# Two of thirty gathered columns per router block picked out of an on-chip table instead

## The chip, the cores and the metric

The kernel runs on one core of one Trainium2 chip. The metric is the device time of one launch in microseconds; the figure for the kernel before is the median of three runs. One further execution was recorded by the hardware profiler, and all rows below are from that one.

## The reference, cut to what matters

A message-passing layer is followed by a mixture of four experts whose router is a graph attention over 131,072 edges (plus one self loop per node). For each edge the router needs a row of its source node, 24 numbers: 16 features `h` (4 heads by 4 experts), 4 source scores and 4 destination scores.

```python
x = x + _L0_gnn_ref(_layernorm(x), stack([src, dst]), W, b)      # 6250 x 256, 200000 edges
# router and experts on 6250 tokens (loops = one edge per node)
h = (x_flat @ W_gat).reshape(M, HEADS, NUM_EXPERTS)
e = leaky_relu(a_src[src] + a_dst[dst], negative_slope=0.2)
ee = exp(e - segment_max(e, dst)[dst])
denom = segment_sum(ee, dst)
agg = segment_sum(h[src] * (ee / denom[dst])[:, :, None], dst) + b_gat
scores = layernorm(agg, ln_gamma, ln_beta).mean over heads
topk_s, topk_i = top_k(scores, 2);  w = softmax(topk_s)
for ei in range(4):
    g = where(topk_i == ei, w, 0).sum(-1)
    out = out + g * (gelu(x @ W1[ei] + b1[ei]) @ W2[ei] + b2[ei])
```

## The kernel before

The program has three stages. First the edges of the first layer are sorted and their rows gathered and summed with one-hot matrix products. Then comes the stage of the change, the router and the experts together. Last, sums are collected per node, the gates computed and the expert outputs weighed and stored.

In the middle stage the sorted edges and markers, 128 x 1073, stand in SBUF, 128 partitions with 1073 columns each. They are cut into 36 blocks of 30 columns (`GW`; the last block has 23). A row of 24 numbers per entry is fetched from `tab_d` in HBM, into one of three slots of `edge_ring` (`GG` = 3), by one indirect DMA per column, issued by GpSimd (`gather_block`, L707). So a column is 128 rows of 96 bytes. The same table, 128 partitions x 50 x 24 numbers, also stands in SBUF as `table`.

DVE takes a block when its gathers have landed (`router_block`, L1583 to L1631): scans for the scores and the running maximum, then it waits for ScalarE's Exp (L902, semaphore `block_exp`), then twenty scans for the running sums (L1628), and SyncE stores the block (L598). GpSimd may refill a slot when the block that used it is stored (`block_stored`) and DVE has copied its list of indices (`slot_ready`), so GpSimd can be up to two blocks ahead of DVE.

Beside it, TensorE and ScalarE work through the experts in `expert_chunk`: 12 chunks of 512 tokens (and a short one first), four experts `e` in each. An expert is four products with W1 (L1084) with a Gelu behind each (L893), and four groups of products with W2 (L1093, L1094) with one copy of the output behind them (L898). Behind experts 0, 1 and 2 ScalarE runs the Exp of one router block, so one chunk goes with three blocks, and expert 3 is passed with no block. TensorE's banks 0 to 3 are used by the experts, banks 4 to 7 are free in this stage.

Every fp32 product is two instructions of TensorE in the trace.

## Time and profile before

| | |
|---|---|
| median of 3 runs | 3685.77 us (3684.28 to 3686.68) |
| profiled execution, its own time | 3684.18 us |
| its span in the trace | 3682.4 us |
| first and last gather of the router | 2187.9 us, 3535.1 us |
| router gathers, count | 1073 |
| GpSimd busy, share of the span | 72% |
| DVE, TensorE, ScalarE busy | 56%, 68%, 39% |
| granted TensorE clock, mean | 0.847 of full speed |

The span is the time between the first and the last instruction; the profiled execution took 1.8 us more than its span. Shares of busy time are means over all three stages, and the stage between 2187.9 and 3535.1 us is the one that the change touches. In rows of the timeline, `[27.27 <-DMA ...]` is the idle time ahead of an instruction and what ended it.

### The profile page before, as it was taken

The page shows a single profiled execution, that of the slowest core. Times are in us where ns is not written, and L with a number is a line of the kernel's source. Part 1 is how long each engine was busy: PE and PEld are TensorE (multiplying, and loading weights), DVE is VectorE, ACT ScalarE, POOL GpSimd, SP SyncE. Part 2 cuts the span into 40 slices and gives each one's busy share as a digit, 9 for nine tenths or more (in the row PEclk, how much of TensorE's full clock was granted, in tenths as well). Part 3 has the DMA queues.
Part 4 walks back from the last instruction along what each step waited for, and adds up shares of the span by engine and source line. Part 5 has one row for each costly group of instructions (what it writes and reads, how often), then busy time and mean ns, then how long its engine had stood idle before and what let it go on. Part 6 is the DMA issues. An engine that isn't in the chain of part 4 may idle for free.

```text
span 3682.4 us, 50262 instructions
## 1 busy us (share of the span) xinstructions
PE 2496.6 (68%) x8581; PEld 1541.0 (42%) x8581; DVE 2058.2 (56%) x5644; ACT 1424.8 (39%) x4241; POOL 2636.3 (72%) x2760
## 2 busy tenths in 40 slices
PE   3777767776767766667666668776557676576746
PEld 2444444454444444444444445443334333343425
DVE  8868788877776777777767653323222222323246
ACT  4357666654444444444444313222122221222214
POOL 3467777777777777777777767777777777777761
PEclk8878999888888888888888868998888888898978
DMA  5134444444444444444444442222212222222236
GB/s 160 45 105 116 116 115 114 115 110 115 116 116 116 116 115 116 116 116 116 115 115 115 125 121 74 50 47 41 45 35 45 46 45 41 40 45 41 50 127 251
DMA packets 183449, 346.81 MB, mean 94 GB/s; under 512 B 50076, under 2 KB 115813, under 8 KB 183248
## 3 DMA queue, kind: packets, MB, share of 16 engines
q0 software_dynamic: 111008, 238.19, 26.9%
q1 hardware_dynamic: 70976, 105.23, 8.0%
q8 instruction: 78, 1.28, 0.1%
q14 instruction: 123, 1.01, 0.1%
q10 hardware_dynamic: 1264, 1.11, 0.1%
HBM read 284.17 MB, written 60.17 MB: 94 GB/s over the span
## 4 chain that ended last, share of the span: by engine, by line
POOL 39%; DMA 23%; issue 18%; DVE 7%; PE 7%; SPq 4%; ACT 1%; DVEq 0%; POOLq 0%; ACTq 0%
POOL big L707 28%; DMA gathered<-h_d,big 22%; POOL gathered L692 10%; PE ps L1046 4%; SPq L540 4%; POOL big L724 1%; DVE big L1469 1%; PE ps L967 1%; ACT junk L768 1%; DVE big L1158 1%; DVE big L1159 1%; DVE big L1198 1%; PE ps L989 0%; DVE big L1188 0%; DVE big L1742 0%
## 5 line engine op out<-in xcount | busy, mean ns | idle before, releaser
L692 POOL DMA_INDIRECT gathered<-h_d,big x1564 | 1485.3, 950 | 493.3 <-issue 279.4
L1046 PE MATMUL ps<-gathered,mid 128*128 x3512 | 1275.5, 499 | 572.3 <-SPq L537 336.5
L707 POOL DMA_INDIRECT big<-tab_d,big x1073 | 1021.4, 952 | 327.0 <-issue 327.0
L1046 PEld LDWEIGHTS ps<-gathered,mid 128*128 128x128 f32 x3512 | 723.5, 228 | 942.2 <-issue 813.1
L1084 PE MATMUL ps<-late,weights 128*128 128x512 f32 (+1 forms) x832 | 411.0, 645 | 390.2 <-ACT gathered L893 383.4
L1469 DVE TENSOR_TENSOR big<-big,ps 128x280 f32 x878 | 387.7, 442 | 373.0 <-PE ps L1046 357.8
L757 ACT ACTIVATE ps<-big 128x576 f32<-128x576 f32 (+3 forms) x342 | 222.2, 650 | 668.7 <-DVEq L1509 606.4
L1598 DVE COPY big<-flags 128x30 int32 x33 | 6.4, 192 | 797.0 <-DMA big<-tab_d,big 797.0
L1446 DVE SCALAR_TENSOR_TENSOR mid<-ps,big,step_rows 128x256 f32<-128x256 f32 x878 | 415.1, 473 | 37.9 <-DVE big L1159 22.8
L1084 PEld LDWEIGHTS ps<-late,weights 128*128 128x128 f32 x832 | 166.9, 216 | 610.5 <-ACT gathered L893 413.8
L1093 PE MATMUL ps<-weights,gathered 128*128 128x256 f32 x1568 | 391.1, 392 | 39.1 <-ACT gathered L893 39.1
L849 ACT ACTIVATE oh_lo<-digit_axis,big 128x128 bf16<-128x128 f32 x1024 | 395.4, 386 | 0.0
L848 ACT ACTIVATE oh_hi<-digit_axis,big 128x64 bf16<-128x64 f32 x1024 | 341.1, 333 | 31.9 <-PE ps L1052 31.8
L1093 PEld LDWEIGHTS ps<-weights,gathered 128*128 128x128 f32 x1568 | 282.3, 190 | 158.2 <-ACT gathered L893 80.3
L1455 DVE BATCH_NORM_STATS2 big<-big x580 | 247.8, 427 | 103.4 <-DVE big L1159 32.0
L1158 DVE TENSOR_TENSOR big<-big,ps 128x576 f32<-128x576 f32 (+3 forms) x342 | 249.8, 730 | 12.7 <-ACT ps L757 12.0
L1159 DVE TENSOR_TENSOR big<-big,ps 128x576 f32<-128x576 f32 (+3 forms) x342 | 249.6, 730 | 0.0
L898 ACT ACTIVATE mid<-ps 128x1024 f32<-128x1024 f32 (+1 forms) x52 | 50.6, 974 | 510.0 <-PE ps L1094 510.0
L893 ACT ACTIVATE gathered<-ps,b1s 128x512 f32<-128x512 f32 (+1 forms) x208 | 133.9, 661 | 196.5 <-PE ps L1084 195.6
L843 ACT ACTIVATE step_rows<-big 128x2 f32 x878 | 165.3, 190 | 68.6 <-DVE mid L1446 43.5
L1052 PE MATMUL ps<-oh_hi,oh_lo 128*128 128x64 bf16 x1024 | 171.5, 205 | 0.0
L1052 PEld LDWEIGHTS ps<-oh_hi,oh_lo 128*128 128x128 bf16 x1024 | 112.2, 110 | 93.3 <-issue 11.9
(307 smaller groups left out, 1935.6 us busy)
## 6 DMA issues: line engine op xcount, KB each, us to landing
gathered<-h_d,big POOLq DMA_INDIRECT x1564, 2.8
y_d<-mid SPq DMA_DIRECT2D x48, 512.0 KB, 2.8
big<-tab_d,big POOLq DMA_INDIRECT x1073, 2.4
sums_d<-big SPq DMA_DIRECT2D x35, 360.0 KB, 2.3
weights<-y_d SPq DMA_DIRECT2D x12, 1024.0 KB, 9.5
h_d<-gathered SPq DMA_DIRECT2D x25, 280.0 KB, 2.2
xT_d<-gathered SPq DMA_DIRECT2D x25, 256.0 KB
big<-in_x SPq DMA_DIRECT2D x3, 2048.0 KB, 10.2
```

The source lines that it names most:

```text
L692: nc.gpsimd.indirect_dma_start(gathered[:, n % RING, t, :], None, h_d[:, :], bass.IndirectOffsetOnAxis(ap=tile_cols[c][:, at:at + 1], axis ...
L707: nc.gpsimd.indirect_dma_start(edge_ring[:, g, q, :], None, tab_d[:, :], bass.IndirectOffsetOnAxis(ap=gat_slot[:, g, q:q + 1], axis=0)).th ...
L848: nc.scalar.activation(oh_hi[:, q % HQ, :], digit_axis[:, 0:64], ACT.Sign, bias=dig_hi[:, q:q + 1])
L849: nc.scalar.activation(oh_lo[:, q % HQ, :], digit_axis[:, :], ACT.Sign, bias=dig_lo[:, q:q + 1]).then_inc(digit_ready, 1)
L1046: last = nc.tensor.matmul(ps_step[k % PRING], onehot[:, k % RING, t, :], flat[:, bass.ds(slot + t * DX, DX)], start=(t == 0), stop=(t == W ...
L1052: nc.tensor.matmul(ps_hist, oh_lo[:, q % HQ, :], oh_hi[:, q % HQ, :], start=False, stop=False).then_inc(digit_done, 1)
L1084: last = nc.tensor.matmul(bank(f % 2)[:, 0:T], w1s[:, e, k, f * P:(f + 1) * P], xc[:, 0:tiles, k * P:(k + 1) * P], start=(k == 0), stop=(k ...
L1093: nc.tensor.matmul(y, hidden[:, e % 2, f, n * P:(n + 1) * P], w2s[:, e, f, :], start=(f == 0), stop=False)
L1158: V.tensor_tensor(tlo, lo, hi, ALU.min)
L1159: last = V.tensor_tensor(thi, lo, hi, ALU.max)
L1446: V.scalar_tensor_tensor(out=onehot[:, k % RING, :, :], in0=ps_iota.unsqueeze(1).to_broadcast([P, WIN, P]), scalar=block_base[:, k:k + 1], ...
L1469: V.tensor_tensor(nodes[:, bass.ds(col, DX)], nodes[:, bass.ds(col, DX)], ps_step[k % PRING], ALU.add).then_inc(step_added, 1)
```

## The change

In 34 of the 36 blocks (all but the first and the last) the last two columns (`PICKS` = 2) are no longer gathered. GpSimd issues 28 gathers for such a block instead of 30. The two columns are made on chip, for block k+1 while block k is in work, in steps:

1. DVE compares `iota_c` with the low seven bits of the indices, once per column (`low_hot`, 128x128).
2. TensorE transposes both into bank 7, and ScalarE copies them to SBUF (`low_hot_t`, 128x256).
3. TensorE multiplies `low_hot_t` with the whole table (`pick`, 1200 columns in three products, banks 4 to 6). In each partition this gives all 50 rows whose low digit is the wanted one.
4. DVE masks these with the high digit (`choose`, 128x1200 from PSUM) and sums over the 50 (`tensor_reduce`) to 24 numbers.
5. DVE copies both columns into the block's slot at the block's start (128x48).

Steps 3 and 4 run once for each column, and there is one set of PSUM banks for both, so the second product waits for the first choice. Column 0 is picked between the second and third group of W2 products of expert e and chosen by DVE behind the inputs of the Exp in block k. Column 1 is picked behind the second W1 product of the next expert and chosen at the start of block k+1, ahead of the wait for its gathers. For the third block of a chunk the next expert with a pick is expert 0 of the next chunk. The lists of low and high digits are copied once, in `route_flags` (35 x 2 numbers each).

```diff
@@ layout
-        junk = sb("junk", [P, RAW_W[1]], BF16)
+        scratch = sb("scratch", [P, 64 * HQ // 2 + P * HQ // 2 + (RAW_W[1] + 1) // 2])
+        products = scratch[:, 0:NBP * ROW].rearrange("p (n f) -> p n f", f=ROW)
+        picked_rows = scratch[:, NBP * ROW:NBP * ROW + PICKS * ROW].rearrange("p (m f) -> p m f", f=ROW)
+        low_hot = step_iota[:, 0:PICKS * P].rearrange("p (m c) -> p m c", m=PICKS)
+        low_hot_t = step_iota[:, PICKS * P:2 * PICKS * P].rearrange("p (m c) -> p m c", m=PICKS)
+        ps_pick = ps[:, 4 * 512:4 * 512 + NBP * ROW]
@@ GpSimd
             for g in range(GG):
-                gather_block(0, g, GW, True)
+                gather_block(0, g, GW - PICKS if g else GW, True)
             with pool.Fori(1, NCH - 1) as i:
                 for g in range(GG):
-                    gather_block(i, g, GW, False)
+                    gather_block(i, g, GW - PICKS, False)
@@ ScalarE, expert_chunk, behind the four Gelu
+                    if e in picks:
+                        act.wait_ge(low_turned, (i - 1) * GG + e + 1)
+                        nc.scalar.activation(low_hot_t, bank(7)[:, 0:PICKS * P].rearrange("p (m c) -> p m c", m=PICKS),
+                                             ACT.Copy).then_inc(low_copied, 1)
@@ TensorE
+            def pick(j, m):
+                pe.wait_ge(rows_chosen, j * PICKS + m + 1)
+                flat_table = table.rearrange("p n f -> p (n f)")
+                for a in range(0, NBP * ROW, 512):
+                    b = min(a + 512, NBP * ROW)
+                    last = nc.tensor.matmul(ps_pick[:, a:b], low_hot_t[:, m, :], flat_table[:, a:b], start=True, stop=True)
+                last.then_inc(rows_picked, 1)
@@ TensorE, expert_chunk
                         last.then_inc(up_done, 1)
+                        if f == 1 and e in rest:
+                            for m in range(1, PICKS):
+                                pick((i - 1) * GG + e - 1, m)
+                    j = (i - 1) * GG + e
+                    if e in picks:
+                        pe.wait_ge(low_ready, j + 1)
+                        for m in range(PICKS):
+                            last = nc.tensor.transpose(bank(7)[:, m * P:(m + 1) * P], low_hot[:, m, :], ident[:, :])
+                        last.then_inc(low_turned, 1)
...
+                        if n == 1 and e in picks:
+                            pe.wait_ge(low_copied, j + 1)
+                            pick(j, 0)
@@ DVE
+            def choose(j, m):
+                at = j * PICKS + m
+                dve.wait_ge(rows_picked, at + 1)
+                dve.wait_ge(rows_chosen, at + 1)
+                V.scalar_tensor_tensor(out=products, in0=iota_c[:, 0:NBP].unsqueeze(2).to_broadcast([P, NBP, ROW]),
+                                       scalar=high_of[:, bass.ds((j + 1) * PICKS + m, 1)],
+                                       in1=ps_pick.rearrange("p (n f) -> p n f", f=ROW),
+                                       op0=ALU.is_equal, op1=ALU.mult).then_inc(rows_masked, 1)
+                dve.wait_ge(rows_masked, at + 1)
+                V.tensor_reduce(picked_rows[:, m, :], products.rearrange("p n f -> p f n"), axis=AX.X, op=ALU.add).then_inc(rows_chosen, 1)
@@ DVE, router_block
-                dve.wait_ge(gat_in[g], i * (16 * GW) + 16 * width)
+                if prepares:
+                    for m in range(PICKS):
+                        last = V.tensor_scalar(low_hot[:, m, :], iota_c[:, :], low_of[:, bass.ds((k + 1) * PICKS + m, 1)], None, ALU.is_equal)
+                    last.then_inc(low_ready, 1)
+                if picked:
+                    for m in range(1, PICKS):
+                        choose(k - 1, m)
+                dve.wait_ge(gat_in[g], i * (16 * (GW - PICKS)) + 16 * (width - PICKS if picked and g else width))
+                if picked:
+                    dve.wait_ge(rows_chosen, k * PICKS + 1)
+                    V.tensor_copy(rows[:, GW - PICKS:GW, :], picked_rows)
...
                 V.tensor_tensor(exps[:, :, HEADS:2 * HEADS], m_run[:, 0:width, :], m_run[:, 1:width + 1, :], ALU.subtract).then_inc(block_expo, 1)
+                if prepares:
+                    choose(k, 0)
                 dve.wait_ge(block_exp, k + 1)
```

In DVE's program, at the seam of two blocks inside the loop, there stood before (L1630 ends a block, `gat_in2` is the arrival of the gathers, and the loop's line numbers are those of the kernel before):

```order
L1630 COPY big<-big 128x20 [waits block_steps]
L1598 ISA [waits gat_in2]
L1598 COPY big<-flags 128x30
L1599 ISA
L1599 COPY big<-flags 128x30
L1600 TENSOR_SCALAR big<-flags 128x30
```

In the changed kernel, whose lines have other numbers (L1699 ends the block, `stats` holds the lists of digits, `scratch` the masked rows), there stands:

```order
L1699 COPY big<-big 128x20 [waits block_steps]
L1655 ISA
L1655 TENSOR_SCALAR step_iota<-iota_c,stats 128x128
L1655 ISA
L1655 TENSOR_SCALAR step_iota<-iota_c,stats 128x128
L1630 REGISTER_ALU
L1632 ISA [waits rows_chosen,rows_picked]
L1632 SCALAR_TENSOR_TENSOR scratch<-iota_c,stats,ps 128x1200
L1637 TENSOR_REDUCE scratch<-scratch 128x24 [waits rows_masked]
L1660 REGISTER_ALU
L1663 COPY big<-scratch 128x48 [waits rows_chosen,gat_in1]
L1665 ISA
```

Four instructions have come ahead of the wait for the gathers, and one behind it; the wait for TensorE's product (`rows_picked`) stands ahead of the wait for the gathers.

On the same engine, around the wait for ScalarE's Exp, there stood before:

```order
L1614 TENSOR_TENSOR big<-big 128x30x4 [waits block_steps]
L1615 TENSOR_TENSOR big<-big 128x30x4
L1617 COPY big<-big 128x30x4 [waits block_exp]
L1618 COPY big<-big 128x4
L1620 TENSOR_TENSOR big<-big 128x30x4 x4
```

and now:

```order
L1681 TENSOR_TENSOR big<-big 128x30x4 [waits block_steps]
L1682 TENSOR_TENSOR big<-big 128x30x4
L1632 ISA [waits rows_chosen,rows_picked]
L1632 SCALAR_TENSOR_TENSOR scratch<-iota_c,stats,ps 128x1200
L1637 TENSOR_REDUCE scratch<-scratch 128x24 [waits rows_masked]
L1686 COPY big<-big 128x30x4 [waits block_exp]
```

The choice of column 0 has come between what releases the Exp and the wait for it.

On TensorE, in one expert inside the loop from its third W1 product on, there stood before (L1084 is W1, L1093 and L1094 are W2 and its bias):

```order
L1084 MATMUL ps<-late,weights 128x512 [waits act_done]
L1084 MATMUL ps<-late,weights 128x512
L1082 REGISTER_ALU
L1084 MATMUL ps<-late,weights 128x512 [waits act_done]
L1084 MATMUL ps<-late,weights 128x512
L1087 ISA
L1093 MATMUL ps<-weights,gathered 128x256 [waits y_copied,act_done]
L1093 MATMUL ps<-weights,gathered 128x256 x3
L1094 MATMUL ps<-b2s,ones 128x256
L1093 MATMUL ps<-weights,gathered 128x256 x4
L1094 MATMUL ps<-b2s,ones 128x256
```

and now (here L1112 is W1, L1130 and L1131 are W2; L1101 is `pick`, L1122 the transposes):

```order
L1101 MATMUL ps<-late,step_iota 128x512 [waits rows_chosen]
L1101 MATMUL ps<-late,step_iota 128x512
L1101 MATMUL ps<-late,step_iota 128x176
L1110 REGISTER_ALU
L1112 MATMUL ps<-late,weights 128x512 [waits act_done]
...
L1122 MATMUL ps<-ident,step_iota 128x128 [waits low_ready]
L1122 MATMUL ps<-ident,step_iota 128x128
L1124 ISA
...
L1131 MATMUL ps<-b2s,ones 128x256
L1097 ISA [waits low_copied]
L1101 MATMUL ps<-late,step_iota 128x512 [waits rows_chosen]
L1101 MATMUL ps<-late,step_iota 128x512
```

Six products and two transposes have come into the expert, in front of its W1 product 3, behind its last W1 product and in the middle of its W2 products, with three waits on other engines.

## Rows read from the trace of the kernel before

**Rows 1.** The chain of work that ended last, shares of the span by engine.

```profile
POOL 39%; DMA 23%; issue 18%; DVE 7%; PE 7%; SPq 4%; ACT 1%; DVEq 0%; POOLq 0%; ACTq 0%
```

**Rows 2.** Line L707, the router's gathers: durations in ns, and who waited.

```profile
L707 POOL DMA_INDIRECT big<-tab_d,big x1073: 940/944/1374, 2187.9 to 3535.1; - x179
...
  DVE big L1598: 797.0, 32
```

**Rows 3.** Timeline of GpSimd, 24 gathers in a row, first and last.

```profile
2839.54 0.94 POOL L707 DMA_INDIRECT big<-tab_d,big  x1 [0.30 <-issue]
...
2868.25 0.94 POOL L707 DMA_INDIRECT big<-tab_d,big  x1 [0.30 <-issue]
```

**Rows 4.** Timeline of DVE over one block and to the next.

```profile
2868.29 0.18 DVE L1598 COPY big<-flags 128x30 int32 x1 [27.27 <-DMA big<-tab_d,big]
...
2872.25 0.27 DVE L1615 TENSOR_TENSOR big<-big 128x120 f32<-128x120 f32 x1
2872.99 0.22 DVE L1617 COPY big<-big 128x120 f32<-128x120 f32 x1 [0.47 <-ACT big L902]
...
2878.62 0.18 DVE L1630 COPY big<-big 128x20 f32<-128x20 f32 x1
2906.05 0.19 DVE L1598 COPY big<-flags 128x30 int32 x1 [27.25 <-DMA big<-tab_d,big]
```

**Rows 5.** Timeline of ScalarE, the Exp of blocks 0, 1 and 3.

```profile
2271.66 0.40 ACT L902 ACTIVATE big<-big 128x240 f32<-128x240 f32 x1
...
2291.23 0.40 ACT L902 ACTIVATE big<-big 128x240 f32<-128x240 f32 x1
...
2348.64 0.40 ACT L902 ACTIVATE big<-big 128x240 f32<-128x240 f32 x1
```

**Rows 6.** Timeline of TensorE: transposes, then W1, W2 and W1 products.

```profile
2185.95 1.94 PE L956 MATMUL ps<-ident,gathered 128*128 128x128 f32 x8 [1.18 <-DVE gathered L1542]
...
2800.91 3.70 PE L1084 MATMUL ps<-late,weights 128*128 128x512 f32 x8 [1.28 <-ACT gathered L893]
2805.39 1.99 PE L1093 MATMUL ps<-weights,gathered 128*128 128x256 f32 x8 [0.78 <-ACT gathered L893]
...
2875.01 6.52 PE L1084 MATMUL ps<-late,weights 128*128 128x512 f32 x8 [16.47 <-ACT gathered L893]
```

**Rows 7.** Timeline of SyncE, first block's store; DMA issues of the page (last column: us to landing).

```profile
2278.05 0.34 SPq L598 DMA_DIRECT2D sums_d<-big  x1
...
sums_d<-big SPq DMA_DIRECT2D x35, 360.0 KB, 2.3
```

**Rows 8.** Timeline of DVE and GpSimd: a reduction, a compare, a gather.

```profile
2220.50 1.26 DVE L1562 TENSOR_REDUCE small<-flags 128x1 f32<-128x1073 f32 x1
2220.63 0.94 POOL L707 DMA_INDIRECT big<-tab_d,big  x1 [0.30 <-issue]
...
2223.58 0.28 DVE L1569 TENSOR_SCALAR big<-iota_c,head_node 128x128 f32<-128x128 f32 x1
```

**Rows 9.** Timeline of DVE and GpSimd in the last stage, a mask from SBUF.

```profile
3566.08 1.50 DVE L1660 SCALAR_TENSOR_TENSOR big<-iota_c,head_node,big 128x1225 f32<-128x1225 f32 x1
3566.26 2.13 POOL L724 DMA_INDIRECT big<-sums_d,end_idx  x1 [0.30 <-issue]
```

**Rows 10.** Timeline of DVE and GpSimd in the first stage, an operation reading PSUM.

```profile
1292.92 0.71 DVE L1158 TENSOR_TENSOR big<-big,ps 128x544 f32<-128x544 f32 x1
1292.99 0.95 POOL L692 DMA_INDIRECT gathered<-h_d,big  x1 [0.30 <-SPq L542]
```

**Rows 11.** Groups by line, 205 to 2180 us and 2640 to 2980 us: count, busy us, mean ns.

```profile
L692 POOL DMA_INDIRECT gathered<-h_d,big x1564 | 1485.3, 950 | 493.3 <-issue 279.4 <-SPq L542 201.8 <-DMA h_d<-gathered 12.1
...
L707 POOL DMA_INDIRECT big<-tab_d,big x271 | 258.0, 952 | 82.6 <-issue 82.6
```

**Rows 12.** Windows, first stage and router stage: us, then busy us of PE, PEld, DVE, ACT, POOL; clock.

```profile
205.00:2180.00 1975.00, 1373.18 (x4960) 888.05 (x4960) 1444.48 (x3182) 986.32 (x3499) 1485.29 (x1564) 0.85 0.42 115
2300.00:3320.00 1020.00, 680.49 (x2057) 374.92 (x2056) 261.70 (x1269) 215.27 (x263) 772.83 (x812) 0.85 0.21 43
```

50 lines of the change are left out of this document (35 added, 15 removed).

## The prediction

> **What bounds the kernel now.** The chain of waits first. The largest share belongs to GpSimd with 39%, and with the landings of its DMAs and its issue it is 80% [rows 1]. So I looked at who waits for the router's gathers. There are 1073 of them from 2187.9 to 3535.1 us, median 0.944 us, and DVE waits 797 us for them in 32 places [rows 2]. The timeline of GpSimd shows that it waits for nobody: 23 steps from 2839.54 to 2868.25 us make 1.248 us each, 0.94 of work and 0.30 of issue, across a block's end too [rows 3]. The timeline of DVE shows the other side: a block starts at 2868.29, ends at 2878.8, and the next starts at 2906.05 after 27.25 us of waiting [rows 4]. A block is thus 37.76 us, which is 30 steps of 1.248 (37.45) and 0.31 more. The reader is to see that in this stage the number of gathers is the time, and that the 0.31 are gathers slowed while DVE works.
>
> **What is removed.** 34 blocks lose 2 gathers, 68 in all. Each is a step of 1.248 us: 84.9 us. All of it lies on the path, since GpSimd is never idle between gathers. The whole stage divided by its steps, 1347.2 / 1072 = 1.257, would give 85.5; that counts the slowed gathers too, which do not go away with the picks, so I take 84.9.
>
> **What is added on DVE**, per block:
> - Two compares of 128x128: 0.28 each, the same form [rows 8]: 0.56.
> - Two masks of 128x1200 with one operand in PSUM. The same form of 1225 columns from SBUF took 1.50 [rows 9]; reading PSUM is not shown at this size, but 544 columns with an operand in PSUM took 0.71 [rows 10], which scales to 1.57. I take 1.5: 3.0.
> - Two reductions of 1200: 1.26 for 1073 [rows 8], scaled 1.4: 2.8. Read with a stride here; if that doubled it, 5.6.
> - One copy of 48 columns: 0.2, as L1598 [rows 4].
>
> That is 6.6 us (at most 9.4), beside 10.5 us of work and 27 us of waiting in each block [rows 4]. It fits into the wait and costs nothing. Without that cover it would be 34 x 6.6 = 224 us.
>
> **What is added on TensorE and ScalarE**, per expert with a pick. Eight W1 instructions of 512 columns take 3.70 us [rows 6], 0.46 each, and a product is two of them; 1200 columns are 1200/512 x 2 x 0.46 = 2.2 us, twice 4.3. Four transposes (eight instructions) took 1.94 [rows 6], so two take 1.0, of which the idle 0.78 ahead of W2 [rows 6] hides most: 0.3 to 1.0. ScalarE's copy of 256 columns is about 0.4, as the Exp of 240 [rows 5]; it lies beside the W2 products. In sum 4.9 us. The first four Exp show how fast experts go when they are late and wait for nobody: one takes 19.6 us, and four, 2271.66 to 2348.64, take 77.0 [rows 5]. With three picks a chunk takes 77.0 + 14.7 = 91.7 us. GpSimd will need 3 x 35.4 = 106 us for three blocks. So 14 us are left per chunk, and the experts stay beside the gathers.
>
> **Who waits for whom.** Behind DVE's new wait for `rows_picked` stand the block's Exp results, its scans, its store (`block_stored`) and the next list of indices (`slot_ready`); GpSimd waits for these last two. The narrowest place is the start, where DVE waits for the first Exp, at 2271.66 [rows 5]. GpSimd comes to block 3 after 30 + 28 + 28 gathers, 2187.9 + 86 x 1.248 = 2295.2. Block 0 is stored at 2278.05 and 2.3 later [rows 7], plus one pick and the transposes, 3.2: 2283.6. That leaves 11.6 us. Block 3 is the fourth Exp, now 2348.64 + 17.9 = 2366.5, with its store at 2375; GpSimd asks at 2401. In the steady state the first block of a chunk comes behind two experts (77.0 - 2 x 19.6 = 37.8, and 4.9 for the picks), 43 us behind the Exp ahead of it, against a block of 35.4. DVE will wait some 8 us there for ScalarE, and GpSimd, up to two blocks ahead, does not notice. Column 1 of a chunk's third block is picked only in the next chunk's expert 0, about 25 us after its Exp, chosen by 28: still ahead of the gathers at 31.
>
> **What the gathers pay.** DVE does 10.5 us a block today and the gathers lose 0.31 [rows 3, 4]. In the first stage DVE is busy 1444 of 1975 us [rows 12] and the mean gather is 950 ns, in the router stage 952 [rows 11], against 940 undisturbed [rows 2]. By that rate the added 6.6 us cost 0 to 0.2 a block; I take 0.1, 3.4 us. One row speaks against it: a gather that began 0.18 us into the mask L1660 took 2.13 us instead of 0.94 [rows 9]. That mask reads two wide operands from SBUF. An operation with one operand in PSUM, begun 0.07 us ahead of a gather, left it at 0.95 [rows 10], and a reduction of 1.26 us left one at 0.94 [rows 8]. The new mask has one operand in PSUM and belongs to the latter. The Trainium skill (SBUF — State Buffer, "Who interferes with whom") says that copies and tensor_scalar in a two-port mode lock GpSimd out for the whole instruction, a pair of SBUF inputs only GpSimd's reads, and reductions never. The trace agrees for the reduction. By it only the compares and the copy would block, up to their 0.8 us a block, 26 us in all, and the forecast would be 3627.
>
> **Sum.** 84.9 less 3.4, less 0.4 for the two list copies (two of 0.2, as L1598), is 81.1 us. Against the profiled execution's own 3684.2 that gives 3603.1; the median is 1.6 higher, so 3604. The end of the program, from the last gather, is the same work. The last block has no pick and nothing is prepared in the last two, so nothing new stands behind the last gather.
>
> **Rivals.**
> - The gathers keep their number but the DVE work blocks them (slower). Place: masks and reductions against L707. If each mask costs a gather 1.19 as in [rows 9] and each reduction as much, a block pays 4.8: 34 x 4.8 = 162, and the kernel ends at 3685.8 - 84.9 + 162 = 3763. It decides from 2.5 us a block on. For it: that one row. Against it: [rows 8, 10, 11]. With the masks alone it is 81 us, 3682, no change.
> - The experts become the bound. If both products run at the slow rate of the first W1 products after a pause (6.52 for eight [rows 6], 3.8 per pick) and one full choice of 2.9 is waited for, an expert with a pick gets 11.5 longer, a chunk 111.5 instead of 106, and eleven chunks 60 us: 3664. For it: the granted clock is 0.85 [rows 12]. Against it: TensorE pauses less in the changed kernel, and the 6.52 include waits for Gelu.
> - The compares and the copy block in full, 26 us as worked out above from their own durations: 3627. The trace bears it out only in part, since DVE's many copies of each block cost 0.31 together.
>
> **How the numbers follow.** The forecast has 0.80 with a range of its own from 3598 (no new loss, 85.5 gained) to 3612 (0.3 a block lost). The compares blocking in full or half, up to 3630, has 0.08; the experts as bound, 3612 to 3675, 0.05; masks alone, no change, 0.03; masks and reductions, slower, 0.04. The range 3597 to 3622 holds the forecast and half of the next case. About 0.2% is what a measurement of this kernel can tell from no change. Faster is 0.80 + 0.08 + 0.05, and the rest is as listed.
>
> **What would show it.** Right: 1005 gathers, their step still 1.25 and no idle time on GpSimd but issue; blocks 35.4 apart; DVE's idle time for gathers down from 27 to about 18 us. Masks near 1.5, reductions near 1.4, no W1 product slower. Wrong: a mean gather over 0.97 us, GpSimd waiting for `block_stored` or `slot_ready`, or DVE starting blocks at intervals set by `rows_picked`. A reduction far over 3 us because of its stride would be the cheapest way for me to be wrong about the cover, though it takes 18 us more a block before it moves the end.

## The result, and the profile after

The changed kernel takes 3595.71 us (median of 4 runs, 3594.31 to 3597.16), the kernel before on the same chip 3685.03 (median of 4, 3680.96 to 3686.68). The ratio is 0.9759 with an interval from 0.9742 to 0.9776: 89 us less. Forecast were 3604 us and a range from 3597 to 3622, so the time lies 8 us below the forecast and 1.3 us below the range's low end. Those 1.3 us are within the interval (3590 to 3602 us on this base) and would prove nothing; what shows that a term was wrong is the stage in the trace, which fell by 90.1 us where the sum had 84.9 less 3.4, 81.5.

The profiled execution took 3594.31 us with a span of 3592.3. The chain of the changed kernel, by engine, answers to [rows 1]:

```profile
POOL 39%; DMA 25%; issue 18%; DVE 7%; PE 5%; SPq 4%; ACT 2%; DVEq 0%; POOLq 0%; ACTq 0%
```

It reads as before: GpSimd, the landings of its DMAs and its issue are 82% of it. The router's gathers, now at L722, answer to [rows 2]; this is the view of one line, durations in ns:

```profile
L722 POOL DMA_INDIRECT big<-tab_d,big x1005: 940/944/1188, 2187.2 to 3444.3; - x168
...
  issue: 306.3, 1005
...
  DVE big L1663: 265.1, 28
```

There are 68 fewer, GpSimd waits between them for nothing but issue, and DVE waits for them 265 us instead of 797. From first to last they take 1257.1 us, where they took 1347.2: 90.1 less. What lies ahead of the first and behind the last differs by 0.7 us each way, so the whole gain is in this stage.

It is more than the 84.9 us of 68 steps. At an undisturbed step of 1.2485 us (an estimate from the rows of gathers with no work of DVE beside them), 1072 steps are 1338.4 and 1004 are 1253.5. The gathers before thus lost 8.8 us in the stage and those after lose 3.6. From here on "the loss" is this number: first to last gather of the stage, less 1.2485 for each step. Each loss is read from one traced execution. In twelve of the sixteen traces the gathers beside no DVE work step by 1.2481 to 1.2488 us on average, but in four (late64, after_late1000, mix322 and mix332_fast) by 1.2499 to 1.2502. There the number is 1.4 to 1.7 us too high, and elsewhere up to 0.4 too low; where it matters the text also gives the loss by the execution's own step, which is 9.0 for the kernel before and 4.0 for the changed one.

The new work of DVE by form (the same mask, reduction and compare in all blocks) answers to [rows 8, 9]; count, then busy us, mean ns, then the idle time ahead:

```profile
L1637 DVE TENSOR_REDUCE scratch<-scratch 128x24 f32<-128x1200 f32 x68 | 206.4, 3035 | 2.3
L1632 DVE SCALAR_TENSOR_TENSOR scratch<-iota_c,stats,ps 128x1200 f32<-128x1200 f32 x68 | 99.3, 1460 | 216.3 <-PE ps L1101 216.3
...
L1663 DVE COPY big<-scratch 128x48 f32<-128x48 f32 x34 | 7.0, 206 | 265.7 <-DMA big<-tab_d,big 265.1
```

The mask took 1.46 us, with its operand in PSUM, as long as forecast (1.5). The reduction took 3.04 where 1.4 were taken. DVE also waits 216 us for TensorE's product ahead of the mask. GpSimd has no idle time but its issue, so this wait moved no gather: it uses up time in which DVE waited for gathers before. The pick on TensorE, from its timeline, answers to [rows 6]: one after a pause first, then one between W2 products, then W1 products after a pause:

```profile
2796.52 4.37 PE L1101 MATMUL ps<-late,step_iota 128*128 128x512 f32 x6 [7.20 <-DVE scratch L1637]
...
2810.20 2.28 PE L1101 MATMUL ps<-late,step_iota 128*128 128x512 f32 x6
...
2829.49 6.37 PE L1112 MATMUL ps<-late,weights 128*128 128x512 f32 x8 [8.48 <-ACT gathered L908]
```

Timeline of ScalarE, the Exps of the first chunk and of one in the steady state; it answers to [rows 5]:

```profile
2272.82 0.40 ACT L921 ACTIVATE big<-big 128x240 f32<-128x240 f32 x1
...
2294.86 0.40 ACT L921 ACTIVATE big<-big 128x240 f32<-128x240 f32 x1
...
2358.86 0.40 ACT L921 ACTIVATE big<-big 128x240 f32<-128x240 f32 x1
...
2449.45 0.40 ACT L921 ACTIVATE big<-big 128x240 f32<-128x240 f32 x1
2476.17 0.40 ACT L921 ACTIVATE big<-big 128x240 f32<-128x240 f32 x1 [4.68 <-DVE big L1682]
2511.39 0.40 ACT L921 ACTIVATE big<-big 128x240 f32<-128x240 f32 x1 [6.53 <-DVE big L1682]
2554.96 0.40 ACT L921 ACTIVATE big<-big 128x240 f32<-128x240 f32 x1
```

A chunk of experts that nothing holds takes 2358.86 - 2272.82 = 86.0 us (forecast 91.7, before 77.0). In the steady state the three blocks take 2554.96 - 2449.45 = 105.5, or 35.2 each, since ScalarE then waits for DVE, and DVE for the gathers. The window of the router stage answers to the second of [rows 12]: us, busy us of PE, PEld, DVE, ACT and POOL, granted clock, DMA share, GB/s.

```profile
2300.00:3320.00 1020.00, 861.47 (x2650) 478.19 (x2648) 566.75 (x1597) 244.62 (x320) 771.62 (x816) 0.93 0.21 46
```

DVE does more than twice the work, TensorE a quarter more at a higher granted clock (0.93 against 0.85), and GpSimd, with 816 gathers where it had 812, is busy 1.2 us less. This last number is the surprise: DVE works more, and each gather loses less.

### Where the gathers lose

I compared, in each of the 34 blocks, when DVE begins the copy behind the Exp (L1617 before, L1686 after) against the start of the last gather ahead of it. Call this the place of the copy; it lies between 0 and 1.25 us. Before, 17 blocks have it at 0.98 us, and their gathers lose 0.28 us each. Here is one such block of the kernel before, on the timeline of DVE and GpSimd:

```profile
2834.24 0.95 POOL L707 DMA_INDIRECT big<-tab_d,big  x1 [0.30 <-issue]
...
2835.21 0.22 DVE L1617 COPY big<-big 128x120 f32<-128x120 f32 x1 [0.47 <-ACT big L902]
...
2835.42 0.86 DVE L1620 TENSOR_TENSOR big<-big 128x120 f32<-128x120 f32 x4
2835.49 1.03 POOL L707 DMA_INDIRECT big<-tab_d,big  x1 [0.30 <-issue]
...
2836.82 0.94 POOL L707 DMA_INDIRECT big<-tab_d,big  x1 [0.30 <-issue]
2838.07 1.17 POOL L707 DMA_INDIRECT big<-tab_d,big  x1 [0.30 <-issue]
```

One gather takes 1.03 us and the one after the next 1.17, 0.32 lost together. In the changed kernel 15 blocks have the copy at 1.12 us, and lose 0.01 each:

```profile
2830.24 0.94 POOL L722 DMA_INDIRECT big<-tab_d,big  x1 [0.30 <-issue]
2831.36 0.21 DVE L1686 COPY big<-big 128x120 f32<-128x120 f32 x1
2831.49 0.94 POOL L722 DMA_INDIRECT big<-tab_d,big  x1 [0.30 <-issue]
...
2831.60 0.85 DVE L1689 TENSOR_TENSOR big<-big 128x120 f32<-128x120 f32 x4
...
2832.74 0.94 POOL L722 DMA_INDIRECT big<-tab_d,big  x1 [0.30 <-issue]
...
2833.99 0.95 POOL L722 DMA_INDIRECT big<-tab_d,big  x1 [0.30 <-issue]
```

The work behind the copy is the same. The place repeats from block to block, as I read it, because a block starts when its last gather lands, and the same instructions then lie between that landing and the copy: before, with the Exp's wait, they ended at 0.98; with a mask and a reduction (4.5 us) in between, at 1.12. Of the 5.2 us by which the loss fell, 17 x 0.28 = 4.8 is what those blocks lost before. That is the theory the runs had to test, against the rival that fewer gathers or the new work itself lower the loss.

### The profile page after: what moved, and what is told of

The parts are those of the page before. It is cut to its first block, busy times and chain, and to the rows that moved or that the text cites. A ratio compares the mean times of both kernels' runs of the same rounds, so it can differ in the third digit from the quotient of the medians.

```text
span 3592.3 us, 51654 instructions
## 1 busy us (share of the span) xinstructions
PE 2634.5 (73%) x9057; PEld 1616.7 (45%) x9057; DVE 2379.4 (66%) x5884; ACT 1433.7 (40%) x4275; POOL 2564.5 (71%) x2692
## 3 DMA queue, kind: packets, MB, share of 16 engines
q10 hardware_dynamic: 1264, 1.11, 0.1%
## 4 chain that ended last, share of the span: by engine, by line
POOL 39%; DMA 25%; issue 18%; DVE 7%; PE 5%; SPq 4%; ACT 2%; DVEq 0%; POOLq 0%; ACTq 0%
POOL big L722 26%; DMA gathered<-h_d,big 24%; POOL gathered L707 11%; SPq L555 4%; PE ps L1066 3%; POOL big L739 1%; ACT scratch L783 1%; PE ps L987 1%; DVE big L1515 1%; DVE big L1201 1%; DVE big L1202 1%; DVE big L1241 1%; DVE big L1814 1%; DVE big L1242 0%; DVE big L1231 0%
## 5 line engine op out<-in xcount | busy, mean ns | idle before, releaser
L707 POOL DMA_INDIRECT gathered<-h_d,big x1564 | 1484.0, 949 | 492.3 <-issue 276.3
L722 POOL DMA_INDIRECT big<-tab_d,big x1005 | 952.0, 947 | 306.3 <-issue 306.3
L1112 PE MATMUL ps<-late,weights 128*128 128x512 f32 (+1 forms) x832 | 391.4, 618 | 102.8 <-ACT gathered L908 96.0
L1130 PE MATMUL ps<-weights,gathered 128*128 128x256 f32 x1568 | 387.3, 390 | 27.7 <-ACT gathered L908 27.7
L864 ACT ACTIVATE scratch<-digit_axis,big 128x128 bf16<-128x128 f32 x1024 | 395.5, 386 | 0.0
L863 ACT ACTIVATE scratch<-digit_axis,big 128x64 bf16<-128x64 f32 x1024 | 341.3, 333 | 32.9 <-PE ps L1072 32.8
L1130 PEld LDWEIGHTS ps<-weights,gathered 128*128 128x128 f32 x1568 | 283.5, 190 | 115.3 <-ACT gathered L908 48.7
L1112 PEld LDWEIGHTS ps<-late,weights 128*128 128x128 f32 x832 | 161.2, 208 | 287.1 <-issue 172.1
L1632 DVE SCALAR_TENSOR_TENSOR scratch<-iota_c,stats,ps 128x1200 f32<-128x1200 f32 x68 | 99.3, 1460 | 216.3 <-PE ps L1101 216.3
L1101 PE MATMUL ps<-late,step_iota 128*128 128x512 f32 (+1 forms) x408 | 170.0, 557 | 64.5 <-DVE scratch L1637 64.5
L1637 DVE TENSOR_REDUCE scratch<-scratch 128x24 f32<-128x1200 f32 x68 | 206.4, 3035 | 2.3
```

Source lines behind the costliest of these rows:

```text
L707: nc.gpsimd.indirect_dma_start(gathered[:, n % RING, t, :], None, h_d[:, :], bass.IndirectOffsetOnAxis(ap=tile_cols[c][:, at:at + 1], axis ...
L722: nc.gpsimd.indirect_dma_start(edge_ring[:, g, q, :], None, tab_d[:, :], bass.IndirectOffsetOnAxis(ap=gat_slot[:, g, q:q + 1], axis=0)).th ...
L863: nc.scalar.activation(oh_hi[:, q % HQ, :], digit_axis[:, 0:64], ACT.Sign, bias=dig_hi[:, q:q + 1])
L864: nc.scalar.activation(oh_lo[:, q % HQ, :], digit_axis[:, :], ACT.Sign, bias=dig_lo[:, q:q + 1]).then_inc(digit_ready, 1)
L1112: last = nc.tensor.matmul(bank(f % 2)[:, 0:T], w1s[:, e, k, f * P:(f + 1) * P], xc[:, 0:tiles, k * P:(k + 1) * P], start=(k == 0), stop=(k ...
L1130: nc.tensor.matmul(y, hidden[:, e % 2, f, n * P:(n + 1) * P], w2s[:, e, f, :], start=(f == 0), stop=False)
```

## The experiments

Times are medians, and each set ran beside the kernel before on its own chip. The kernel before took 3684.60 us beside drop2, work30, shift_copy and shift_after; 3687.55 beside mask_sbuf, fast_reduce, picks3 and picks3_fast; 3686.68 beside late64, after_late1000, mix322 and mix322_fast; and 3690.85 beside mix332 and mix332_fast. Ratios are to it.

### The gathers left out, and the work kept without leaving out

**drop2**: the kernel before, 68 gathers left out with nothing in their place (those two columns of a block hold zeros or old rows, so the sums differ from the reference's).

```
-                gather_block(i, g, GW, False)
+                gather_block(i, g, GW - 2, False)
...
-                dve.wait_ge(gat_in[g], i * (16 * GW) + 16 * width)
+                dve.wait_ge(gat_in[g], i * (16 * (GW - 2)) + 16 * (width - 2 if picked and g else width))
```

> The kernel before with the 68 gathers left out and nothing in their place: in 34 blocks the last two columns keep old contents, so part of the output's inputs is missing. Phase theory (how much a block's DVE work slows the gathers depends on where its copies and scans fall against the 1.25 us beat of the gathers, not on how much DVE does): DVE's blocks keep the beat of the kernel before, the gathers keep losing about 0.3 us a block, and the time is 3685.0 - 84.9 = 3600, some 4 us slower than the changed kernel, which does more work. Rival (the loss simply falls with fewer gathers, or the changed kernel's 5 us come from elsewhere): 3595 to 3596, equal to the changed kernel. The prediction's own sum, in which DVE's new work costs 3.4 us and the lists 0.4: 3600, and the changed kernel above it.

3600.02 us, ratio 0.9769 (0.9755 to 0.9782). The stage took 1262.9 us, the loss was 9.4, and 15 blocks with the copy at 1.0 us lost 0.29 each. The gathers' line on its page (count, then busy us, mean ns, idle time), where the kernel before has a mean of 952 ns:

```profile
L707 POOL DMA_INDIRECT big<-tab_d,big x1005 | 957.9, 953 | 306.3 <-issue 306.0
```

**work30**: the changed kernel with all its picks, but all 30 columns gathered as well (the picked rows are written over gathered ones).

```
-                    gather_block(i, g, GW - PICKS, False)
+                    gather_block(i, g, GW, False)
```

> The changed kernel with all 30 columns gathered again, and the picks made and copied over two of them all the same: the added work alone. Phase theory: the gathers' loss falls from 10.6 us in the stage to about 5 as in the changed kernel, so 3685.0 - 5 = 3680. The prediction's sum: 3685.0 + 3.8 = 3689. Rival that the experts' chain has become a second bound: above 3690.

3682.12 us, ratio 0.9993 (0.9984 to 1.0002). The interval holds no change, so the time alone tells nothing here. The stage took 1342.0 us against 1347.2 of before, the loss was 3.6, and 18 blocks with the copy at 1.1 us lost 0.04 each. The gathers' line:

```profile
L722 POOL DMA_INDIRECT big<-tab_d,big x1073 | 1016.3, 947 | 327.0 <-issue 327.0
```

The two stand crosswise. Without the added work the loss stays, with 68 gathers fewer; with it the loss falls, with all gathers done. So the number of gathers is not what lowers the loss, and the added work costs the gathers nothing on balance: in the traced execution the stage is 5.2 us shorter with it.

### Moving the copy

**shift_copy**: the kernel before and a copy of 48 columns at the block's start.

```
+                V.tensor_copy(step_iota[:, 0:48], iota_c[:, 0:48])
                 if more:
                     V.tensor_copy(gat_slot[:, g, :], ...)
```

> The kernel before with one more copy of 128x48 on DVE at the start of each block behind the wait for the gathers, and nothing else. Phase theory: DVE's copy behind the Exp moves from 0.98 to about 1.1 us behind the start of a gather in the blocks that wait for nothing but gathers, as in the changed kernel, and these blocks lose nearly nothing: 5 to 7 us faster, 3678 to 3680. Rival (more DVE work costs the gathers more, or nothing): 3685 or a little above.

3687.27 us, ratio 1.0004 (0.9995 to 1.0013), stage 1346.5, loss 8.1. The copy behind the Exp did not move: 15 blocks still had it at 0.97 to 1.03 us and lost 0.28. The added copy started 0.13 us ahead of the place where a block's first instruction had started, and all that follows kept its place. So the expectation (5 to 7 us faster) was missed because the edit did not do what it was meant to, and this run says nothing about the theory.

**shift_after**: the changed kernel and a reduction of 280 columns at the block's start.

```
+                V.tensor_reduce(small[:, 12:13], starts[:, 0:280], axis=AX.X, op=ALU.max)
```

> The changed kernel with a reduction of 280 columns (about 0.35 us) at the start of each block behind the wait for the gathers. Phase theory: the copy behind the Exp comes to about 0.2 us behind the start of a gather, where single blocks lost 0.3 to 0.4 us in both traces, so 6 to 9 us slower than the changed kernel, 3602 to 3605. Rival: 0.35 us a block more on DVE lies in its wait for gathers and costs nothing, 3596.

3599.74 us, ratio 0.977 (0.9756 to 0.9783), stage 1259.2, loss 5.7. Here the copy moved, from 1.12 to 0.1 us behind the next gather in 11 blocks, and those lost 0.23 each; 7 had it at 1.1 and lost 0.07. The direction is the theory's, the size is not: 3602 to 3605 us were expected, and the stage is only 2.1 us longer than the changed kernel's.

**late64**: the kernel before and a reduction of 64 columns right behind DVE's wait for the Exp, where nothing can absorb it.

```
                 dve.wait_ge(block_exp, k + 1)
+                V.tensor_reduce(small[:, 12:13], starts[:, 0:64], axis=AX.X, op=ALU.max)
```

> The kernel before, and in each block, behind DVE's wait for the Exp, one reduction of 64 columns more (about 0.13 us by the smallest rows), so that the copies and products behind the Exp start that much later against the gathers. In the kernel before 17 of 34 blocks start the copy 0.98 us behind a gather's start and lose 0.28 us each in slower gathers; in the changed kernel 15 blocks start it at 1.12 us and lose 0.01. Theory (the place in the gather's 1.25 us at which this copy falls decides): the place moves from 0.98 to about 1.11 us, the gathers' loss in the router stage falls from 8.8 to 4 us or so, the stage from 1347.2 to 1342 to 1343 us. Rival (the place doesn't matter, the loss comes from something else that the change altered): loss of 8 to 9 us, stage of 1347 us. The time as a whole, with the first stage's own spread of some 4 us, 3680 by the theory and 3685 by the rival.

3681.17 us, ratio 0.9986 (0.9977 to 0.9995): 36 instructions added to the kernel before, and its median is 5.5 us lower (2 to 8 by the interval). The traced execution was one of the longer ones, 3686.16 us, with its first gather 4.4 us later than before; its stage took 1343.3 us, 3.9 less than before. The loss was 4.9, or 3.4 by its own step (1.2499). 15 blocks had the copy at 1.1 us and lost 0.03 each by that step. On the timeline of such a block:

```profile
2874.01 0.94 POOL L707 DMA_INDIRECT big<-tab_d,big  x1 [0.30 <-issue]
...
2874.98 0.22 DVE L1617 TENSOR_REDUCE small<-flags 128x1 f32<-128x64 f32 x1 [0.47 <-ACT big L902]
2875.12 0.21 DVE L1618 COPY big<-big 128x120 f32<-128x120 f32 x1
...
2875.25 0.94 POOL L707 DMA_INDIRECT big<-tab_d,big  x1 [0.30 <-issue]
...
2877.75 0.95 POOL L707 DMA_INDIRECT big<-tab_d,big  x1 [0.30 <-issue]
```

The copy starts 1.11 us behind a gather instead of 0.98, and the gathers of 1.03 and 1.17 us are gone.

**after_late1000**: the same edit on the changed kernel with 1000 columns (1.19 us), to bring the copy back to 0.98.

> The changed kernel, and behind the wait for the Exp one reduction of 1000 columns more (about 1.1 us), which moves the copy from 1.12 us behind a gather's start to about 0.98 us behind the next one's. Theory of the place: the 15 or so blocks lose 0.28 us each again, the gathers' loss rises from 3.6 to about 8 us, the stage from 1257.1 to 1261 us. Rival (the place doesn't matter): 3.6 us and 1257 us, 3596 us as a whole; a second rival is that the long reduction itself slows a gather, which would show as slow gathers ahead of the copy and not behind it.

3604.13 us, ratio 0.9774 (0.9761 to 0.9787), 8 us over the changed kernel's on another chip. The stage took 1265.4 us, the loss was 11.9, or 10.2 by its own step (1.2501). 18 blocks had the copy at 0.97 us and lost 0.28 each by that step, just as the 17 blocks of the kernel before. One of them:

```profile
2836.00 1.19 DVE L1686 TENSOR_REDUCE small<-flags 128x1 f32<-128x1000 f32 x1
2836.14 0.95 POOL L722 DMA_INDIRECT big<-tab_d,big  x1 [0.30 <-issue]
2837.10 0.22 DVE L1687 COPY big<-big 128x120 f32<-128x120 f32 x1
...
2837.39 1.01 POOL L722 DMA_INDIRECT big<-tab_d,big  x1 [0.30 <-issue]
```

The gather beside the long reduction took 0.95, so the reduction costs nothing; over these 18 blocks the first gather behind the copy took 0.07 and the third 0.19 longer, the pattern of the kernel before (0.09 and 0.18 over its 17 blocks). The loss rose by 8.3 us where 4.4 were expected. Some 2 of these 8.3 are the longer step of this execution and no loss; by the own steps it rose from 4.0 to 10.2, 4.8 of it in the 18 blocks and the rest in blocks at other places. The direction was tested both ways: moved off 0.98, the loss by the own steps falls from 9.0 to 3.4; moved onto it, it rises from 4.0 to 10.2.

### What one operand in PSUM is worth

**mask_sbuf**: the changed kernel, the mask reading `table` in SBUF instead of the product in PSUM (the row picked is then not the right one, the work is the same).

```
-                                       in1=ps_pick.rearrange("p (n f) -> p n f", f=ROW),
+                                       in1=table[:, :, :],
```

> The changed kernel with both masks reading the table in SBUF instead of TensorE's product in PSUM; the picked rows are not the right ones, all waits stay. It makes the operation one with two wide SBUF operands, like the one mask in the last stage beside which a gather took 2.13 us. Theory that such a pair blocks a gather and one PSUM operand does not: most masks meet the start of a gather or its sensitive part and cost it up to 1.2 us; 68 masks give 20 to 80 us, 3615 to 3675. Rival (the 2.13 had another cause, such as the loads of expert outputs that began then): 3596.

3650.44 us, ratio 0.9893 (0.9873 to 0.9913): more than half of the gain is gone. The stage took 1308.6 us, the loss 55.1. Two masks on the timeline, one begun ahead of a gather and one together with it:

```profile
2904.33 1.47 DVE L1632 SCALAR_TENSOR_TENSOR scratch<-iota_c,stats,late 128x1200 f32<-128x1200 f32 x1
2904.50 2.11 POOL L722 DMA_INDIRECT big<-tab_d,big  x1 [0.30 <-issue]
...
2990.42 1.47 DVE L1632 SCALAR_TENSOR_TENSOR scratch<-iota_c,stats,late 128x1200 f32<-128x1200 f32 x1 [14.71 <-PE ps L1101]
2990.43 0.94 POOL L722 DMA_INDIRECT big<-tab_d,big  x1 [0.30 <-issue]
2991.68 1.02 POOL L722 DMA_INDIRECT big<-tab_d,big  x1 [0.30 <-issue]
```

The first gather ends at 2906.61, 0.81 us behind the mask's end at 2905.80. The last one ends at 2992.70, 0.81 behind 2991.89. This holds for all 68 masks: the gather that starts from 0.16 to 1.28 us into a mask ends 0.81 to 0.83 us behind the mask's end, and the two begun up to 0.03 us into one are spared. Over their 0.94 us these 68 took 43.9 us in sum, most of the 51.5 by which the loss rose. In the changed kernel, with its mask reading PSUM, none of the 80 gathers begun inside a mask took over 0.95 us, and none of the 156 begun inside a reduction over 0.96. The first rival of the prediction was thus a real mechanism, and this one operand decided against it. The Trainium skill (SBUF — State Buffer, "Who interferes with whom") says that a DVE instruction with two SBUF inputs contends with GpSimd's reads, and that one with a single SBUF input, outside the two-port modes, does not contend with GpSimd. The runs agree for these masks: 68 gathers held up with two inputs in SBUF, none with one.

**fast_reduce**: the masked rows written so that the reduction reads side by side.

```
-        products = scratch[:, 0:NBP * ROW].rearrange("p (n f) -> p n f", f=ROW)
+        products = scratch[:, 0:NBP * ROW].rearrange("p (f n) -> p f n", f=ROW)
```

> The changed kernel with the masked rows written so that the reduction reads side by side. The reduction takes about 1.4 us instead of 3.04; the mask may take longer, up to 3 us if its strided write costs what the strided read did. DVE and the experts' chain are covered by the gathers: within 3 us of the changed kernel, either way by the beat. Rival (DVE's chain takes part in the bound): up to 10 us faster.

3600.9 us, ratio 0.9761 (0.9745 to 0.9778); stage 1266.0, loss 12.5. The two groups of DVE by form:

```profile
L1632 DVE SCALAR_TENSOR_TENSOR scratch<-iota_c,stats,ps 128x1200 f32<-128x1200 f32 x68 | 162.5, 2390 | 218.4 <-PE ps L1101 218.3
L1637 DVE TENSOR_REDUCE scratch<-scratch 128x24 f32<-128x1200 f32 x68 | 95.4, 1403 | 2.3
```

The stride moved from the reduction's read (3.04 to 1.40 us) to the mask's write (1.46 to 2.39), 0.7 us less for a pick. The kernel did not gain by it, since the copy came to 0.4 us in 18 blocks, which lost 0.5 each: 5 us slower than the changed kernel, where no more than 3 either way were expected.

### How many picks the experts carry

**picks3** and **picks3_fast**: three columns picked in each block, the third pick behind the fourth group of W1 products, with either reduction.

```
-    PICKS = 2
+    PICKS = 3
...
-                        if f == 1 and e in rest:
-                            for m in range(1, PICKS):
-                                pick((i - 1) * GG + e - 1, m)
+                        if f in (1, 3) and e in rest:
+                            pick((i - 1) * GG + e - 1, (f + 1) // 2)
```

> Three picks instead of two, the third product behind the fourth W1 product of the next expert. If GpSimd stays the bound: 34 x 1.25 = 42 us less, 3553. The experts ran free at 86.0 us a chunk in the changed kernel; a third pick adds 2.2 us and a wait for DVE's second choice, about 3 to 6 us for each of three experts, 95 to 104 us, against 3 x 33.9 = 101.8 for the gathers. So 3553 if they stay under it, up to 3580 if not. Rival (the experts are already the bound): no gain over 3596.

3633.5 us, ratio 0.9854 (0.9838 to 0.9871). GpSimd idled for 30.9 us in 8 places inside the stage. A chunk of experts took 30.6 + 30.8 + 44.7 = 106 us, more than the 81 x 1.2485 = 101.1 that three blocks of gathers take, and GpSimd then waited 55.9 us ahead of the node gathers for the last sums. Expected were 3553 to 3580: the third pick costs an expert far more than the 3 to 6 us that were taken.

> Three picks and the reduction that reads side by side. The second choice is done 1.6 us earlier, and the third is 1.6 shorter: the chunk stays under 101.8 us and the time is 3553, the same as three picks alone or up to 25 us better than it.

3607.04 us, ratio 0.9775 (0.9758 to 0.9792), against 3553 expected. The chunk still took 102.6 to 105.1 us, GpSimd idled 14.5 us in the stage and then 53.3 us ahead of the node gathers for the last sums (13.6 in the changed kernel). The experts bound both: no Exp of ScalarE waits for DVE in either trace.

**mix322** and **mix322_fast**: three picks in one block of three, two in the others; 12 gathers fewer than in the changed kernel.

```
+    PICKED = (3, 2, 2)
+    picked_at = lambda i, g, m: i * sum(PICKED) + (sum(PICKED[:g]) if g >= 0 else -PICKED[g]) + m
...
-                    gather_block(i, g, GW - PICKS, False)
+                    gather_block(i, g, GW - PICKED[g - 1], False)
```

> The changed kernel with three columns picked in one block of each three (seven picks a chunk of the experts instead of six; 12 gathers fewer). If the gathers go on to bound, the stage falls by 12 x 1.2485 = 15.0 us to 1242 us and the time to 3581 us. With three picks in each block the experts' chunk took 105.8 us, with two it takes 86.0 us when nothing holds it, so 6.6 us for each pick beyond two: 92.6 us here, against 83 x 1.2485 = 103.6 us of the gathers, which stay the bound. Rival (the picks of the one block come too late for that block and GpSimd waits there for its list, as with three everywhere): idle time of GpSimd in the stage, 3590 us or more.

3582.36 us, ratio 0.9716 (0.9703 to 0.973), the fastest kernel of the study, 13 us under the changed one and near the 3581 expected. Its traced execution took 3593.39 us, 11 more than the median, so its trace is a slower execution than the median's. In it the stage took 1244.9 us with a loss of 6.4 (5.0 by its own step) and no idle time of GpSimd but issue. Timeline of ScalarE's Exps while the experts are late:

```profile
2377.33 0.40 ACT L923 ACTIVATE big<-big 128x240 f32<-128x240 f32 x1
...
2408.51 0.40 ACT L923 ACTIVATE big<-big 128x240 f32<-128x240 f32 x1
...
2430.72 0.40 ACT L923 ACTIVATE big<-big 128x240 f32<-128x240 f32 x1
...
2472.51 0.40 ACT L923 ACTIVATE big<-big 128x240 f32<-128x240 f32 x1
```

A free chunk takes 95.2 us: the third pick costs its expert 9.1 us, as much as all six picks of the changed kernel's free chunk (86.0 - 77.0 = 9.0). The expectation had taken 6.6.

> The same with the masked rows written so that the reduction reads side by side (mask 2.39 us, reduction 1.40 us instead of 1.46 and 3.04). Two picks in this form lost 12.5 us in slower gathers where the other form lost 3.6, so about 9 us more than mix322 is expected by the theory of the place (3588 to 3590 us); if instead the DVE's length of work were what counts, this one would be the faster by up to 3 us.

3587.59 us, ratio 0.9736 (0.9722 to 0.9749), loss 9.9. The sign came out as the theory has it: the kernel with less DVE work is the slower one. The size was 5 us where some 9 were expected; 8 blocks have the copy at 0.4 us and lose 0.42 each.

**mix332** and **mix332_fast**: `PICKED = (3, 3, 2)`, 11 gathers fewer again.

> Three columns picked in two blocks of each three (eight picks a chunk, 11 gathers fewer than mix322). Experts that are late and wait for nobody took 86.0 us a chunk with six picks and 95.2 with seven (31.18 + 22.21 + 41.79), so 104.3 with eight; the gathers want 82 x 1.2485 = 102.4. If the experts' term decides, they fall behind by 1.9 us a chunk, about 21 us over eleven chunks, of which their lead of some 10 us at the start covers half: GpSimd idle for about 10 us in the stage and a time of 3577 to 3582 us, no better than mix322's 3582. Rival (the picks hide in waiting and the gathers go on to bound): 13.7 us less than mix322, 3569 us.

3593.58 us, ratio 0.9738 (0.9724 to 0.9751), where the expectation had 3577 to 3582 and its rival 3569. GpSimd had no idle time inside the stage and made its last router gather at 3418.9, 25.4 us ahead of the changed kernel's; yet the end is the same. Timeline of ScalarE, three Exps a chunk apart, then the view of the node gathers' line:

```profile
2581.80 0.40 ACT L923 ACTIVATE big<-big 128x240 f32<-128x240 f32 x1
...
2684.23 0.40 ACT L923 ACTIVATE big<-big 128x240 f32<-128x240 f32 x1
...
3400.93 0.40 ACT L923 ACTIVATE big<-big 128x240 f32<-128x240 f32 x1
```

```profile
L741 POOL DMA_INDIRECT big<-sums_d,end_idx x49: 938/944/1755, 3456.2 to 3517.6; - x49
...
  DMA sums_d<-big: 36.3, 1
```

The experts do not wait for the gathers: no Exp waits for DVE, and DVE waits for a gather once, 2.1 us. TensorE's waits for DVE's choices are part of their own pace. That pace is 102.4 us a chunk from the second to the last (2684.23 - 2581.80 = 102.43, and ten chunks from 2376.98 to 3400.93). It is just what 82 gathers take (102.4), and no wait in the trace ties the two, so the experts' late start, an Exp of block 0 at 2274 for rows whose 30 gathers began at 2188.5 (30 steps, 37.5 us), is never made up. It comes out at the end, as 36.3 us ahead of the node gathers instead of 13.6. My expectation gave the experts a lead at the start where they have a lag.

> The same with the reduction that reads side by side. Free experts took 93.1 us a chunk with seven picks in this form (29.1 + 22.22 + 41.78), so 93.1 + 7 = 100.1 with eight, 2.3 less than the gathers' 102.4: the gathers stay the bound, GpSimd idles for nothing but issue, and the time is 13.7 us less than mix322_fast's 3587.6, so 3574 us. Rival (the experts bind here too): idle time of GpSimd and 3580 us or more.

3594.55 us, ratio 0.9735 (0.9721 to 0.9748). The expectation was 3574 us; the time is its rival's (3580 or more), though without the idle time of GpSimd that the rival had. Its first chunk was 99.8 us as expected, the later ones 102.4, and it waited 31.7 us at the end. The faster reduction bought nothing from the second chunk on; in one chunk TensorE waited 4.02 us for DVE's choice ahead of the third pick, which then took 4.37 us instead of 2.28. Why this wait did not shrink with the reduction stays open.

## Why the prediction was wrong, point by point

- **What is removed, 84.9 us**: right. 68 steps of 1.2485, none of them beside other work of GpSimd. The 85.5 that it set aside, which spreads the loss over the steps, would have been wrong in its reason: drop2 kept its whole loss of 9.4 us with 68 gathers fewer.
- **Added on DVE, 6.6 us a block, hidden**: hidden, right. The size was off by the reduction's stride, 3.04 us against 1.4; the second value of that line (doubled by the stride, 5.6 for both) was near, with 6.1. With the compares (0.48 a pair) and the copy the block paid 9.7 us, and DVE still waited 265 us for gathers. That is 9.5 us in each of 28 blocks where 18 were forecast: the longer reductions and the waits for products came out of the same slack.
- **Added on TensorE, 4.9 us an expert**: 3.0 measured, (86.0 - 77.0) / 3. 59 of the 68 picks took 2.2 to 2.3 us as forecast (2.2) and 9, behind a pause, 3.8 to 4.4. As I read the timeline, one of an expert's two picks lies in TensorE's wait for the Gelu, which no run tested. The free chunk was 86.0 against 91.7 forecast, both under the 105 of the gathers, so it moved no time.
- **Who waits for whom**: right. DVE's longest wait at a product was 34.9 us at the first block, and later 13.5 to 16.0 us at the first block of a chunk (8 forecast, there for ScalarE); GpSimd never noticed. With eight picks a chunk the same slack is used up, and the price shows at the end of the stage and not as idle time inside it.
- **What the gathers pay**: this is the step that failed. The prediction added 0.1 us a block, 3.4 us, "by that rate" of work to loss, taken from the mean gather of two stages against "940 undisturbed", which is the shortest gather of [rows 2] and not the 944 of the median. The loss fell instead by 5.2 us. The difference, 8.6 us, covers the error of the forecast (3604 against 3595.7). There is no such rate: work30 has all the added work and loses 3.6, drop2 has none and loses 9.4. What counts is the place of the block's tail against the gathers, and late64 and after_late1000 moved the loss both ways by moving this place. The trace of the kernel before shows what happens there: in the block above, the first of the four products L1620 ends at 2835.70, and the gather of 1.03 us beside it ends 0.82 behind that, at 2836.52. In the same way all 80 router gathers of that trace longer than 0.965 us end 0.81 to 0.83 us (58 of them) or 0.90 to 0.92 us (22, all at the scans L1628) behind the end of a DVE instruction, as the 68 of mask_sbuf do behind a mask; of the quick gathers beside DVE's work about a quarter do, by chance. The prediction had the sign of the row right for its long instructions (the mask in PSUM and the reductions cost nothing, as [rows 8, 10] had it), but took the loss of 0.31 a block in [rows 3, 4] as fixed. It was one value of many, from nothing to 0.5. The place alone does not fix the value either: with the copy at 0.4 us 18 blocks of fast_reduce lost 0.5 each and 7 of mix322 lost 0.12.
- **The range**: its low end stood at "no new loss". Two sums are off: 85.5 from 3685.8 is 3600.3 and not 3598, and 3603.1 + 1.6 is 3604.7, written as 3604. Put right, both would lie further from the result. The bound below that was in the same rows: all of the loss of before gone, 84.9 + 8.8 = 93.7 us, or 3592. The case for it, that a shift of the block's tail can take the loss away, was not among the rivals.
- **The rivals**: blocked by the masks was right as a mechanism with two operands in SBUF (mask_sbuf, 0.65 us a mask on average and nothing for the reductions; 1.19 for both was the worst place), and absent with one in PSUM. Experts as the bound came with three picks (picks3), not with two. Compares and copies blocking for 26 us did not come; the mean gather fell to 947 ns, where over 970 was to prove the forecast wrong.

## What to carry to other kernels

Here one engine issued at a fixed pace and another worked in a pattern that repeated with it, and the second engine's cost to the first was a matter of where the pattern fell, not of how much it did. So a change that moves a block's tail can give back or take some tenths of a us a block, and a range has to reach to both "all of today's loss gone" and "the worst place in each block". Give an instruction that must run beside GpSimd's gathers one operand in PSUM if it would otherwise read two wide ones from SBUF. And when work is moved to an engine that runs beside the bound, compare its free period with the bound's period over a whole chunk, and ask for a margin: at equality, as in mix332, a late start is never made up.

## What the runs showed of the hardware

- A gather begun 0.16 to 1.28 us into a mask with two operands in SBUF ends 0.81 to 0.83 us behind the mask, in 68 of 68 cases; one begun up to 0.03 us into it takes its 0.94. So, as an estimate from these rows, a gather's first 0.13 us or so (0.94 - 0.81) can pass, and at one moment behind it the gather waits until DVE's instruction has ended. The small losses in the other kernels end at a like distance (0.81 to 0.83 or 0.90 to 0.92 us) behind an instruction of DVE, as all 80 slow gathers of the kernel before do; most of these instructions are products and scans that read two operands from SBUF. Which of these block and which don't was not settled: 29 gathers that were 0.13 us old while L1614 ran and 27 while L1610 ran, both with two operands in SBUF, took their 0.94.
- A reduction whose read strides over 96 bytes takes 3.04 us for 1200 columns, side by side 1.40. A mask whose write strides over 200 bytes takes 2.39, side by side 1.46, and reading its operand from PSUM or SBUF makes no difference (1.46 and 1.46).
- 36 reductions of 64 columns added to the kernel before lowered its median by 5.5 us (2 to 8 by the interval).
